# Marks of a graph kernel's scatter stage turned from broadcast numbers, sums' marks as fp32 comparisons, adds set between picks

## The chip, the cores and the metric

One core of one Trainium2 chip. The metric is the device time of one execution in microseconds; the kernel before was run three times.

## What is computed

Two layers of a graph network over 6250 nodes of 128 features and 100,000 edges (src, dst, two edge types). What matters here is the first layer:

```python
h = relu(layernorm(x))
h_i = h[src]; h_j = h[dst]
h_i_r = h_i * cos(theta_r[type]) + c_r
score = (h_i @ W) @ a1 + (h_i_r @ W_r) @ a2 + (h_j @ W) @ a3
e = exp(-leaky_relu(score, 0.2))
x += elu(segment_sum(e * (h_j @ W), src) / segment_sum(e, src))
```

The second layer adds, for each edge, a message of its source and type to the row of its destination. The edges come sorted by dst, and the first layer needs sums by src.

## The kernel before

The 100,000 edge records are laid in HBM (rec_d), with a place for each in an order sorted by blocks of 128 source nodes. The first layer then has two jobs.

**Scatter** (names ending in _a, 104 record groups of GA = 8 chunks of 128 edges, HA = 4 groups in a ring). SP loads the records. VectorE's `mark_records` (line 1068) takes the destination relative to the chunk's window (line 1072), compares it with the numbers 0 to 127 for all eight chunks at once (line 1074, a 128x1024 bf16 mark matrix `one_a`), and makes the row numbers `idx_a` (lines 1077 to 1081). PE's `turn_marks` (line 1597) transposes the eight matrices into bank 0, ScalarE's `copy_marks` (line 1356) copies them to `oneT_a`, PE's `pick_rows` (line 1606) multiplies them with the dense table in three bf16 parts, ScalarE's `copy_rows` copies the picked rows, and POOL writes them to HBM (rows_d) by eight indirect transfers (line 750).

**Sums** (names ending in _b, 180 sum groups g of CB = 6 blocks of 128 edges in source order; KT = 8 groups are a turn of the loop). SP reloads rows. ScalarE's `relative` makes the source numbers relative to their window; the marks `one_b` are made from them, for the first BESIDE = 120 groups by VectorE's `one_hot` (line 1146, one bf16 comparison of 128x768, line 1151), for the other 60 by POOL (line 763). PE's `turn_one_hot` (line 1659) transposes them, ScalarE copies, PE's `src_scores` (line 1671) makes the scores in banks 5 and 6, three blocks in each, and VectorE's `score` (line 1155) picks one number of each edge out of them with six instructions with accumulator (line 1162) and makes the leaky relu. ScalarE takes the exponential, VectorE's `cap` limits it, ScalarE's `weigh` (line 1419) weighs the marks, PE's `weighted_sums` (line 1686) forms the sums of three windows in bank 7, and VectorE's `add_sums` (line 1179) adds them to `acc`, each add linked to the one before it.

The order is written out by hand in each engine's `steps_of`, with an offset to the step g of the loop: marks of g+2, turn of g+1, cap and weighing of g-1, weighted sums of g-2, adds of g-3. PE's step is, in this order: turn g+1, scores g, weighted sums g-2, then in even steps the picks of a record group and in odd ones the turn of the next record marks. VectorE's step is: adds g-3, marks g+2, cap g-1, score g, in even steps the records. `weighted_sums` waits in

```python
pe.wait_ge(b_onew, g + 1)
since(pe, b_added, g)
```

where `b_added` counts groups whose three adds are done. The record groups 47 to 103 are picked beside the sums, one for every two sum groups. Line 1507 is the helper through which all matrix products go. `link` (line 471) puts a semaphore on an instruction and waits for it.

Of the kernel before, what the change touches and what calls it, by code (L numbers as in the profile page):

```python
# [96 lines left out]
def build(nc, x, src, dst, t100, t8, emb, w1, b1, w2, b2, c_r, W, W_r, a, w8, bias, out):  # L97
    with ExitStack() as ctx:
# [162 lines left out]

        one_b, oneT_b, one_a, oneT_a = ring_of(0, HO), ring_of(1, 2), ring_of(2, 2), ring_of(3, 2)
        w8_sb = work[:, 0:R8 * P].rearrange("p (r n) -> p r n", n=P)
# [113 lines left out]
        a_idx = sem("a_idx")  # L377
        a_one = sem("a_one")
        a_turned = sem("a_turned")
# [430 lines left out]
        def _(dve):  # L810
# [257 lines left out]
            def mark_records(i, j):  # L1068

                p, n = j % 2, i * HA + j  # L1070
                dve.wait_ge(a_rec[j], 16 * GA * (i + 1))
                link(v.tensor_tensor(rel_a[:, p, :], rec_a[:, j, :, F_DST], tab_w["d"][:, ds(n * GA, GA)], ALU.subtract))  # L1072
                since(dve, a_turned, n - 1)
                v.tensor_tensor(one_a[:, p, :, :], iota_cb[:, :].unsqueeze(1).to_broadcast([P, GA, P]),  # L1074
                                rel_a[:, p, :].unsqueeze(2).to_broadcast([P, GA, P]), ALU.is_equal).then_inc(a_one, 1)

                link(v.scalar_tensor_tensor(q_a[:, p, :], rel_a[:, p, :], -127.0, rel_a[:, p, :], ALU.add, ALU.mult))
                link(v.tensor_scalar(m_a[:, p, :], q_a[:, p, :], 0.0, OUT, ALU.is_gt, ALU.mult))
                since(dve, a_sent[j], 16 * GA * i)
                v.tensor_copy(rows_a[:, j, :, C_SRC:ROW], rec_a[:, j, :, F_SRC:F_TYPE + 1])  # L1080
                v.tensor_tensor(idx_a[:, j, :], m_a[:, p, :], rec_a[:, j, :, F_POS], ALU.add).then_inc(a_idx, 1)

            def mark_turn(i):
                steps.turn(i, 3 * HA, 7)
                for j in range(HA):
                    mark_records(i, j)
# [3 lines left out]

            steps.turn(0, 3 * HA, 7)
            mark_records(0, 0)
# [62 lines left out]
            def score(i, k):  # L1155

                p, g = k % 2, i * KT + k
                since(dve, b_wg, g - 1)
                for c in range(CB):
                    if c % GB == 0:  # L1160
                        dve.wait_ge(b_got[c // GB], g + 1)
                    last = v.scalar_tensor_tensor(junk_b[:, c, :], iota_c[:, 0:R], rows_b[:, k, c // QB, c % QB, C_TYPE:ROW],  # L1162
                                                  bank[5 + c // GB][:, (c % GB) * R:(c % GB + 1) * R],
                                                  ALU.is_equal, ALU.mult, accum_out=sel_b[:, p, c:c + 1])
                    if c == GB - 1:
                        last.then_inc(b_picked, 1)
                link(last)
# [10 lines left out]

            def add_sums(i, k):

                g = i * KT + k
                w = entries(ENG.DVE, "s", 1, g * GS, GS, NW - 1)
                dve.wait_ge(b_sum, g + 1)
                since(dve, b_added, g)
                for b in range(GB):
                    here = acc[:, ds(w[b], 1), :].rearrange("p o c -> p (o c)")
                    add = v.tensor_tensor(here, here, bank[7][:, b * ACC:(b + 1) * ACC], ALU.add)  # L1187
                    if b < GB - 1:
                        link(add)
                    else:  # L1190
                        add.then_inc(b_added, 1)

            def steps_of(i, ks=range(KT), beside=True):

                records = beside and not (isinstance(i, int) and not 0 <= i < BOTH - 1)
                steps.turn(i, 4 * KT + (3 * HA if records else 0), 1 if beside else BOTH + 1)
                for k in ks:
                    for d, make in ((ADD, add_sums), (MARK, one_hot), (CAP, cap), (0, score)):
                        to, slot = i + (k + d) // KT, (k + d) % KT
                        if isinstance(i, int):  # L1200
                            due = 0 <= to * KT + slot < (BESIDE if make is one_hot else SUMS)
                        else:
                            due = beside or make is not one_hot
                        if due:
                            make(to, slot)
                    if records and k % 2 == 0:
                        mark_records(ALONE + 1 + i, k // 2)
# [99 lines left out]
        def _(act):  # L1307
# [47 lines left out]

            def copy_marks(i, j):
# [4 lines left out]
                s.copy(oneT_a[:, p, :, :].rearrange("p j e -> p (j e)"), bank[0][:, :].bitcast(BF16)[:, 0:GA * P]).then_inc(a_oneT, 1)  # L1361

# [72 lines left out]
            def steps_of(i, ks=range(KT), beside=True):  # L1435
# [7 lines left out]
                for k in ks:  # L1443
                    j = AHEAD + k // 2
                    if k % 2 == 0 and records(k // 2) and not (isinstance(i, int) and i == 0 and k == 0):
                        copy_marks(ALONE + i + j // HA, j % HA)
                    if valid(CAP, k):
                        weight(i + (k + CAP) // KT, (k + CAP) % KT)
                    if valid(TURN, k):
                        copy_one_hot(i + (k + TURN) // KT, (k + TURN) % KT)  # L1450
                    if valid(NEAR, k):
                        relative(i + (k + NEAR) // KT, (k + NEAR) % KT, beside)
# [50 lines left out]
        def _(pe):  # L1503
# [285 lines left out]
```

## Time and profile before

| | us |
|---|---|
| median of 3 runs (2728.35 to 2730.56) | 2728.86 |
| the profiled execution | 2734.13 |
| its span | 2732.3 |

| engine | busy us | share of the span |
|---|---|---|
| PE | 1787.6 | 65% |
| DVE (VectorE) | 1685.8 | 62% |
| ACT (ScalarE) | 955.0 | 35% |
| POOL (GpSimd) | 1968.3 | 72% |

Scatter alone runs from about 135 to 611 us of the span, scatter beside sums from there to about 1306, sums alone to 1552; then come the layer's end, the messages, and from about 1690 the second layer's sums. In the rows below a time is in us from the start of the span, a mean in ns; PEld is PE's weight load, PEclk is the clock that TensorE was granted, as a share of 2.4 GHz. Behind a group's busy time and mean stands the idle time of the engine ahead of it and what ended it.

### The profile page before, as it was taken

Reading aid. Unit: us, or ns where it says so; the run is one execution under the profiler, and the core shown is the slowest. Engines: PE = TensorE matmul, PEld = TensorE weight load, DVE = VectorE, ACT = ScalarE, POOL = GpSimd, SP = SyncE. Lnnn points to the kernel's source line nnn. Section 1 sums busy time; section 2 is a strip of 40 time slices with the busy share of each in tenths; the row PEclk is TensorE's granted clock in tenths of the full one; section 3 lists DMA queues with packets and bytes.
Section 4 is the critical chain, followed back from the end, with each engine's and each line's share of the span. In section 5 each row is a group of like instructions: output and inputs, shape, how many; then the busy total and the mean of one; then the engine's idle time right before and its main releaser. Section 6 shows DMA issues by size and latency. Waiting matters only on the chain.

```text
span 2732.3 us, 62766 instructions
## 1 busy us (share of the span) xinstructions
PE 1787.6 (65%) x13921; PEld 1491.5 (55%) x13922; DVE 1685.8 (62%) x6702; ACT 955.0 (35%) x2685; POOL 1968.3 (72%) x2127
## 2 busy tenths in 40 slices
PE   2777654438888888888788577555555555555554
PEld 2555433327777777667677433555555555555554
DVE  6754451118777777777677675556565565565654
ACT  1622212217767777677788675000000000000000
POOL 0777777777777777777899611777777777777774
PEclk8865656559999999999999888777777777777766
DMA  3022222225444444443333345222222222222225
GB/s 88 20 57 66 52 63 53 54 68 133 115 114 116 117 117 112 112 123 104 88 107 105 91 182 212 55 55 54 55 55 54 55 54 54 55 55 54 55 54 80
DMA packets 397064, 226.26 MB, mean 83 GB/s; under 512 B 276854, under 2 KB 362896, under 8 KB 396970
## 3 DMA queue, kind: packets, MB, share of 16 engines
q1 hardware_dynamic: 344490, 119.28, 18.9%
q0 software_dynamic: 52480, 105.88, 14.1%
q8 instruction: 39, 0.64, 0.1%
q14 instruction: 55, 0.45, 0.1%
HBM read 140.75 MB, written 87.57 MB: 84 GB/s over the span
## 4 chain that ended last, share of the span: by engine, by line
PE 27%; issue 23%; DVE 19%; POOL 14%; DMA 6%; DVEq 4%; ACT 4%; SPq 2%; ACTq 0%; POOLq 0%
PE bank L1507 26%; POOL rows_d L750 12%; DMA rows_d<-area,idx_a 5%; DVE xs L1289 5%; DVE onehots L1162 4%; DVE area L1187 3%; ACT onehots L1425 3%; DVE onehots L1281 3%; DVEq L420 2%; POOL work L763 1%; DVEq L1187 1%; DVE cap_b L1177 1%; DVE sc_b L1168 1%; SPq L575 1%; PE bank L1668 1%
## 5 line engine op out<-in xcount | busy, mean ns | idle before, releaser
L750 POOL DMA_INDIRECT rows_d<-area,idx_a x832 | 917.3, 1103 | 261.8 <-issue 251.7
L801 POOL DMA_INDIRECT area<-msg_d,rec_c x808 | 763.8, 945 | 355.5 <-issue 348.2
L1507 PE MATMUL bank<-area,onehots 128*128 128x128 f32 x3232 | 574.5, 355 | 460.1 <-DVE onehots L1281 232.2
L1507 PEld LDWEIGHTS bank<-area,onehots 128*128 128x128 f32 x3232 | 545.8, 265 | 489.4 <-issue 485.3
L1507 PE MATMUL bank<-table,work 128*128 x5736 | 564.8, 229 | 35.2 <-issue 30.4
L1507 PEld LDWEIGHTS bank<-table,work 128*128 128x128 bf16 x5736 | 435.0, 99 | 160.5 <-issue 63.2
L1289 DVE TENSOR_TENSOR xs<-xs,bank 128x256 f32 x808 | 338.0, 418 | 225.7 <-PE bank L1507 109.9
L1425 ACT ACTIVATE onehots<-work,cap_b 128x128 f32<-128x128 bf16 x1080 | 334.8, 392 | 103.9 <-DVE cap_b L1177 98.6
L1507 PE MATMUL bank<-xs,onehots 128*128 128x130 f32 x2160 | 296.3, 289 | 101.0 <-DVE area L1187 100.4
L1281 DVE TENSOR_SCALAR onehots<-table,rel_c 128x256 f32<-128x256 f32 x808 | 248.5, 368 | 145.8 <-PE bank L1507 140.0
L1507 PEld LDWEIGHTS bank<-xs,onehots 128*128 128x128 f32 x2160 | 265.7, 197 | 117.1 <-issue 96.8
L1162 DVE SCALAR_TENSOR_TENSOR onehots<-iota_c,xs,bank 128x100 bf16<-128x100 f32 x1080 | 271.4, 312 | 14.8 <-PE bank L1507 13.6
L1187 DVE TENSOR_TENSOR area<-area,bank 128x130 f32 x540 | 157.0, 291 | 159.4 <-issue 92.9
L763 POOL TENSOR_SCALAR work<-iota_cb,rel_b 128x128 bf16<-128x128 bf16 x360 | 209.2, 601 | 19.7 <-issue 11.9
L1361 ACT COPY work<-bank 128x1024 bf16<-128x1024 bf16 x104 | 105.5, 1014 | 283.9 <-PE bank L1603 276.6
L1080 DVE COPY area<-rec_a 128x16 f32<-128x16 f32 x104 | 22.3, 214 | 293.2 <-DMA rows_d<-area,idx_a 290.8
L1603 PE MATMUL bank<-identb,work 128*128 128x128 bf16 x832 | 82.5, 259 | 182.6 <-DVE work L1074 175.2
L1417 ACT COPY work<-bank 128x768 bf16<-128x768 bf16 x180 | 143.7, 798 | 121.3 <-PE bank L1668 120.5
L1603 PEld LDWEIGHTS bank<-identb,work 128*128 128x128 bf16 x832 | 66.5, 117 | 192.0 <-DVE work L1074 165.2
L1370 ACT COPY area<-bank 128x387 f32<-128x387 f32 (+1 forms) x312 | 125.0, 440 | 74.6 <-PE bank L1507 52.7
L1074 DVE TENSOR_TENSOR work<-iota_cb,rel_a 128x1024 bf16<-128x1024 bf16 x104 | 127.4, 1225 | 5.4 <-DVE rel_a L1072 0.2
L1408 ACT ACTIVATE rel_b<-xs,tab_w_s 128x2 f32<-128x2 f32 x540 | 121.4, 294 | 16.5 <-DMA xs<-rows_d 16.5
(217 smaller groups left out, 1589.1 us busy)
## 6 DMA issues: line engine op xcount, KB each, us to landing
xs<-rows_d SPq DMA_DIRECT2D x540, 132.0 KB
msg_d<-area SPq DMA_DIRECT2D x49, 512.0 KB, 2.6
rec_a<-rec_d SPq DMA_DIRECT2D x832, 2.5 KB
rows_d<-area,idx_a POOLq DMA_INDIRECT x832
rec_c<-rec_d SPq DMA_DIRECT2D x808, 2.5 KB
area<-msg_d,rec_c POOLq DMA_INDIRECT x808
out_x<-xs SPq DMA_DIRECT2D x1, 3072.0 KB
xs<-in_x SPq DMA_DIRECT2D x6, 448.0 KB, 6.4
```

What stands on the lines that cost most here:

```text
L750: nc.gpsimd.indirect_dma_start(out=rows_d[0:E + (PARTS - 1) * TAIL, :], out_offset=bass.IndirectOffsetOnAxis(ap=idx_a[:, j, c:c + 1], axis=0),
L763: last = nc.gpsimd.tensor_scalar(one_b[:, k % HO, c, :], iota_cb[:, :], rel_b[:, k % 2, c // QB, c % QB:c % QB + 1], None, ALU.is_equal)
L801: nc.gpsimd.indirect_dma_start(out=msg_c[:, g, j, :], out_offset=None, in_=msg_d[:, :], in_offset=bass.IndirectOffsetOnAxis(ap=rec_c[:, g, ...
L1074: v.tensor_tensor(one_a[:, p, :, :], iota_cb[:, :].unsqueeze(1).to_broadcast([P, GA, P]), rel_a[:, p, :].unsqueeze(2).to_broadcast([P, GA, ...
L1162: last = v.scalar_tensor_tensor(junk_b[:, c, :], iota_c[:, 0:R], rows_b[:, k, c // QB, c % QB, C_TYPE:ROW], bank[5 + c // GB][:, (c % GB) ...
L1187: add = v.tensor_tensor(here, here, bank[7][:, b * ACC:(b + 1) * ACC], ALU.add)
L1281: last = v.tensor_scalar(one_c[:, g % (HC // 2), j, :], wide[:, :], rel_c[:, g, j:j + 1], None, ALU.is_equal)
L1289: link(v.tensor_tensor(here, here, bank[2 * g + j // 2][:, j % 2 * WIDE:(j % 2 + 1) * WIDE], ALU.add))
L1417: s.copy(oneT_b[:, k % 2, :, :].rearrange("p j e -> p (j e)"), bank[4][:, :].bitcast(BF16)[:, 0:CB * P]).then_inc(b_oneT, 1)
L1425: last = s.activation(onew_b[:, p, c, :], one_b[:, k % HO, c, :], ACT.Copy, scale=cap_b[:, p, c:c + 1])
L1507: return t_.matmul(o, l, r, start=start, stop=stop)
L1603: last = t_.transpose(bank[0][:, :].bitcast(BF16)[:, c * P:(c + 1) * P], one_a[:, j % 2, c, :], identb[:, :])
```

## The change

In the scatter stage VectorE makes no mark matrices any more. PE transposes each chunk's column of relative numbers, now bf16, broadcast over 128 columns; ScalarE takes |row number - x| out of the bank and in a second pass relu(1 - that), which is 1 where they agree and 0 elsewhere. The marks for the sums are six fp32 comparisons instead of one bf16 comparison, while VectorE makes them. VectorE's step becomes: marks g+2, load of the window numbers, cap g-1, first add of g-3, picks of the first half of g, second add, picks of the second half, third add, the rest of the score, the records.

```diff
-        rel_a = sb("rel_a", [P, 2, GA])
+        rel_a = sb("rel_a", [P, 2, GA], BF16)
...
# mark_records
-                link(v.tensor_tensor(rel_a[:, p, :], rec_a[:, j, :, F_DST], tab_w["d"][:, ds(n * GA, GA)], ALU.subtract))
                 since(dve, a_turned, n - 1)
-                v.tensor_tensor(one_a[:, p, :, :], iota_cb[:, :].unsqueeze(1).to_broadcast([P, GA, P]),
-                                rel_a[:, p, :].unsqueeze(2).to_broadcast([P, GA, P]), ALU.is_equal).then_inc(a_one, 1)
+                v.tensor_tensor(rel_a[:, p, :], rec_a[:, j, :, F_DST], tab_w["d"][:, ds(n * GA, GA)],
+                                ALU.subtract).then_inc(a_rel, 1)
+                dve.wait_ge(a_rel, n + 1)
...
# one_hot of VectorE
-                v.tensor_tensor(one_b[:, k % HO, :, :], iota_cb[:, :].unsqueeze(1).to_broadcast([P, CB, P]),
-                                rel_b[:, k % 2, :, :].rearrange("p b q -> p (b q)").unsqueeze(2).to_broadcast([P, CB, P]),
-                                ALU.is_equal).then_inc(b_one, 1)
+                for c in range(CB):
+                    last = v.tensor_scalar(one_b[:, k % HO, c, :], iota_c[:, :], rel_b[:, k % 2, c // QB, c % QB:c % QB + 1],
+                                           None, ALU.is_equal)
+                last.then_inc(b_one, 1)
...
+            def pick_scores(i, k, half):
+
+                p, g = k % 2, i * KT + k
+                if half == 0:
+                    since(dve, b_wg, g - 1)
+                dve.wait_ge(b_got[half], g + 1)
+                for c in range(half * GB, (half + 1) * GB):
                     last = v.scalar_tensor_tensor(junk_b[:, c, :], iota_c[:, 0:R], rows_b[:, k, c // QB, c % QB, C_TYPE:ROW],
...
# steps_of of VectorE, in place of the loop over add_sums, one_hot, cap, score
+                    if valid(k, MARK, BESIDE) and (beside or isinstance(i, int)):
+                        one_hot(*place(k, MARK))
+                    if adding:
+                        w = windows_of(*place(k, ADD))
+                    if valid(k, CAP):
+                        cap(*place(k, CAP))
+                    if adding:
+                        to, slot = place(k, ADD)
+                        g = to * KT + slot
+                        dve.wait_ge(b_sum, g + 1)
+                        since(dve, b_added, g)
+                        added = steps.put(add_block(w, 0))
+                    if scoring:
+                        pick_scores(i, k, 0)
+                    if adding:
+                        steps.after(added)
+                        added = steps.put(add_block(w, 1))
+                    if scoring:
+                        picked = pick_scores(i, k, 1)
+                    if adding:
+                        steps.after(added)
+                        add_block(w, 2).then_inc(b_added, 1)
+                    if scoring:
+                        score(i, k, picked)
...
# ScalarE, in place of the one copy in copy_marks
+            def distances(i, j):
...
+                s.activation(dist_a[:, p, :, :].rearrange("p j e -> p (j e)"), bank[0][:, :].bitcast(BF16)[:, 0:GA * P],
+                             ACT.Abs, bias=iota_p[:, 0:1], scale=-1.0).then_inc(a_dist, 1)
+
+            def make_marks(i, j):
...
+                s.activation(oneT_a[:, p, :, :].rearrange("p j e -> p (j e)"), dist_a[:, p, :, :].rearrange("p j e -> p (j e)"),
+                             ACT.Relu, bias=ones[:, 0:1], scale=-1.0).then_inc(a_oneT, 1)
...
# turn_marks of PE
-                pe.wait_ge(a_one, n + 1)
-                since(pe, a_oneT, n)
+                pe.wait_ge(a_rel, n + 1)
+                since(pe, a_dist, n)
...
-                    last = t_.transpose(bank[0][:, :].bitcast(BF16)[:, c * P:(c + 1) * P], one_a[:, j % 2, c, :], identb[:, :])
+                    last = t_.transpose(bank[0][:, :].bitcast(BF16)[:, c * P:(c + 1) * P],
+                                        rel_a[:, j % 2, c:c + 1].to_broadcast([P, P]), identb[:, :])
```

In ScalarE's step `distances` stands where `copy_marks` stood, ahead of the exponential, and `make_marks` behind the copy of the sums' turned marks. PE's order of steps is unchanged.

## Rows read from the trace of the kernel before

**Rows 1.** Busy time of the engines by stretch (us, PE's granted clock, DMA share, GB/s)
```profile
1000.00:1100.00 100.00, 83.90 (x897) 71.70 (x897) 79.11 (x378) 70.94 (x222) 78.98 (x70) 0.97 0.44 116
1380.00:1440.00 60.00, 53.24 (x571) 44.35 (x570) 44.90 (x287) 52.96 (x175) 55.25 (x96) 1.00 0.38 108
1800.00:1900.00 100.00, 57.38 (x320) 54.54 (x320) 59.83 (x180) 0.00 (x0) 75.62 (x81) 0.73 0.27 55
```

**Rows 2.** Line 750 by itself: durations in ns, min/median/max
```profile
L750 POOL DMA_INDIRECT rows_d<-area,idx_a x832: 971/972/2228, 135.8 to 1305.4; - x167
```

**Rows 3.** Groups of POOL, 130 to 611 us and 611 to 1307 us
```profile
L750 POOL DMA_INDIRECT rows_d<-area,idx_a x360 | 366.0, 1017 | 117.9 <-issue 108.5 <-ACT area L1370 9.2 <-DVE idx_a L1081 0.3
...
L750 POOL DMA_INDIRECT rows_d<-area,idx_a x473 | 552.3, 1168 | 144.2 <-issue 143.6 <-ACT rel_b L1408 0.3 <-DVE idx_a L1081 0.3
```

**Rows 4.** Timeline, VectorE and POOL, 902 to 906 us (start, duration, x count)
```profile
902.74 1.16 DVE L1187 TENSOR_TENSOR area<-area,bank 128x130 f32 x3 [0.52 <-issue]
...
903.81 0.95 DVE L1151 TENSOR_TENSOR work<-iota_cb,rel_b 128x768 bf16<-128x768 bf16 x1
903.95 1.66 POOL L750 DMA_INDIRECT rows_d<-area,idx_a  x1 [0.30 <-issue]
```

**Rows 5.** Costliest groups of the whole execution, forms kept apart
```profile
L801 POOL DMA_INDIRECT area<-msg_d,rec_c x808 | 763.8, 945 | 355.5 <-issue 348.2 <-PE bank L1507 5.2 <-DMA rec_c<-rec_d 2.1
...
L1281 DVE TENSOR_SCALAR onehots<-table,rel_c 128x256 f32<-128x256 f32 x808 | 248.5, 368 | 145.8 <-PE bank L1507 140.0
...
L1074 DVE TENSOR_TENSOR work<-iota_cb,rel_a 128x1024 bf16<-128x1024 bf16 x104 | 127.4, 1225 | 5.4 <-DVE rel_a L1072 0.2
...
L1361 ACT COPY work<-bank 128x1024 bf16<-128x1024 bf16 x104 | 105.5, 1014 | 283.9 <-PE bank L1603 276.6 <-issue 7.1
```

**Rows 6.** Timeline of PE, a pair in the shared stretch
```profile
904.04 1.58 PE L1507 MATMUL bank<-xs,onehots 128*128 128x130 f32 x12 [1.05 <-DVE area L1187]
...
905.45 2.79 PE L1507 MATMUL bank<-table,work 128*128 x24
...
908.27 0.49 PE L1668 MATMUL bank<-identb,work 128*128 128x128 bf16 x6
...
909.02 1.41 PE L1507 MATMUL bank<-table,work 128*128 x18 [0.26 <-issue]
...
911.47 1.58 PE L1507 MATMUL bank<-xs,onehots 128*128 128x130 f32 x12 [1.03 <-DVE area L1187]
...
912.88 0.61 PE L1603 MATMUL bank<-identb,work 128*128 128x128 bf16 x8
...
913.66 1.27 PE L1507 MATMUL bank<-table,work 128*128 x18
```

**Rows 7.** Timeline of PE and VectorE, sums alone
```profile
1323.23 1.46 PE L1507 MATMUL bank<-table,work 128*128 x18
...
1324.28 0.32 DVE L1162 SCALAR_TENSOR_TENSOR onehots<-iota_c,xs,bank 128x100 bf16<-128x100 f32 x1 [0.55 <-PE bank L1507]
...
1324.52 0.31 DVE L1162 SCALAR_TENSOR_TENSOR onehots<-iota_c,xs,bank 128x100 bf16<-128x100 f32 x1
1324.53 1.57 PE L1507 MATMUL bank<-xs,onehots 128*128 128x130 f32 x12
...
1326.07 0.51 PE L1668 MATMUL bank<-identb,work 128*128 128x128 bf16 x6
```

**Rows 8.** Timeline of PE: first and last record picks, last scores
```profile
618.27 3.32 PE L1507 MATMUL bank<-table,work 128*128 x24 [0.39 <-issue]
...
1270.56 2.97 PE L1507 MATMUL bank<-table,work 128*128 x24
...
1538.57 1.25 PE L1507 MATMUL bank<-table,work 128*128 x18
```

**Rows 9.** Timeline of PE, the last sums; under it that stretch's busy time and clock
```profile
1548.09 2.94 PE L1507 MATMUL bank<-xs,onehots 128*128 128x130 f32 x12 [1.45 <-DVE area L1187]
...
1548.10:1551.00 2.90, 2.90 (x12) 2.62 (x12) 0.00 (x0) 0.00 (x0) 0.00 (x0) 0.50 0.00 0
```

More of the change, by code:

```diff
@@ L260, in ring_of @@
             return work[:, at:at + SIZES[n]].bitcast(BF16).rearrange("p (h s e) -> p h s e", h=h, e=P)
-        one_b, oneT_b, one_a, oneT_a = ring_of(0, HO), ring_of(1, 2), ring_of(2, 2), ring_of(3, 2)
+        one_b, oneT_b, dist_a, oneT_a = ring_of(0, HO), ring_of(1, 2), ring_of(2, 2), ring_of(3, 2)
         w8_sb = work[:, 0:R8 * P].rearrange("p (r n) -> p r n", n=P)
@@ L377, in build @@
         a_idx = sem("a_idx")
-        a_one = sem("a_one")
+        a_rel = sem("a_rel")
+        a_dist = sem("a_dist")
         a_turned = sem("a_turned")
@@ L1083, in mark_turn @@
             def mark_turn(i):
-                steps.turn(i, 3 * HA, 7)
+                steps.turn(i, 2 * HA, 7)
                 for j in range(HA):
@@ L1089, in sums_table @@
                 make_table(1 + t, tot[f"s{t}"], TAIL, KS[t], KD + sum(KS[:t]), NW, -P, EDGES[t], ROWS[t])
-            steps.turn(0, 3 * HA, 7)
+            steps.turn(0, 2 * HA, 7)
             mark_records(0, 0)
@@ L1150, in one_hot, with score @@
                 since(dve, b_onew, g + 1 - HO)
-                v.tensor_tensor(one_b[:, k % HO, :, :], iota_cb[:, :].unsqueeze(1).to_broadcast([P, CB, P]),
-                                rel_b[:, k % 2, :, :].rearrange("p b q -> p (b q)").unsqueeze(2).to_broadcast([P, CB, P]),
-                                ALU.is_equal).then_inc(b_one, 1)
-            def score(i, k):
+                for c in range(CB):
[3 more added lines that the diff above has]
+            def pick_scores(i, k, half):
                 p, g = k % 2, i * KT + k
[L1158 to L1161, printed above, removed]
+                if half == 0:
+                    since(dve, b_wg, g - 1)
+                dve.wait_ge(b_got[half], g + 1)
+                for c in range(half * GB, (half + 1) * GB):
                     last = v.scalar_tensor_tensor(junk_b[:, c, :], iota_c[:, 0:R], rows_b[:, k, c // QB, c % QB, C_TYPE:ROW],
-                                                  bank[5 + c // GB][:, (c % GB) * R:(c % GB + 1) * R],
+                                                  bank[5 + half][:, (c % GB) * R:(c % GB + 1) * R],
                                                   ALU.is_equal, ALU.mult, accum_out=sel_b[:, p, c:c + 1])
-                    if c == GB - 1:
-                        last.then_inc(b_picked, 1)
-                link(last)
+                if half == 0:
+                    last.then_inc(b_picked, 1)
+                else:
+                    return steps.put(last)
+            def score(i, k, picked):
+                p, g = k % 2, i * KT + k
+                steps.after(picked)
                 link(v.scalar_tensor_tensor(sc_b[:, p, :], sel_b[:, p, :], c_all[:, 0:1],
@@ L1177, in cap, with windows_of @@
                 v.tensor_scalar(cap_b[:, p, :], wg_b[:, p, :], TOP, None, ALU.min).then_inc(b_cap, 1)
[L1179 to L1191, printed above, removed]
+            def windows_of(i, k):
+                return entries(ENG.DVE, "s", 1, (i * KT + k) * GS, GS, NW - 1)
@@ L1193, in steps_of, with add_block, place, valid @@
+            def add_block(w, b):
+                here = acc[:, ds(w[b], 1), :].rearrange("p o c -> p (o c)")
+                return v.tensor_tensor(here, here, bank[7][:, b * ACC:(b + 1) * ACC], ALU.add)
             def steps_of(i, ks=range(KT), beside=True):
                 records = beside and not (isinstance(i, int) and not 0 <= i < BOTH - 1)
-                steps.turn(i, 4 * KT + (3 * HA if records else 0), 1 if beside else BOTH + 1)
-                for k in ks:
[L1198 to L1205, printed above, removed]
+                steps.turn(i, 4 * KT + (2 * HA if records else 0), 1 if beside else BOTH + 1)
+                def place(k, d):
+                    return i + (k + d) // KT, (k + d) % KT
+                def valid(k, d, end=SUMS):
+                    return not isinstance(i, int) or 0 <= i * KT + k + d < end
+                for k in ks:
+                    adding, scoring = valid(k, ADD), valid(k, 0)
+                    if valid(k, MARK, BESIDE) and (beside or isinstance(i, int)):
[22 more added lines that the diff above has]
+                        score(i, k, picked)
@@ L1445, in steps_of @@
                     if k % 2 == 0 and records(k // 2) and not (isinstance(i, int) and i == 0 and k == 0):
-                        copy_marks(ALONE + i + j // HA, j % HA)
+                        distances(ALONE + i + j // HA, j % HA)
                     if valid(CAP, k):
@@ L1450, in steps_of @@
                         copy_one_hot(i + (k + TURN) // KT, (k + TURN) % KT)
+                    if k % 2 == 0 and records(k // 2) and not (isinstance(i, int) and i == 0 and k == 0):
+                        make_marks(ALONE + i + j // HA, j % HA)
                     if valid(NEAR, k):
```

7 lines of the change are left out of this document (5 added, 2 removed).

## The prediction

> **What bounds the kernel now.** I read the busy time by stretch first, then the costliest groups, then the timeline of single steps. [rows 1] are three stretches: the one in which records are scattered and sums are formed side by side, the one with sums alone, and the last stage, which the change doesn't touch. In the first, PE is busy 84% and POOL 79%, in the second PE 89% and POOL 92%. The reader should see that two engines are nearly full in each, and that PE's granted clock goes with its load: 0.97 and 1.00 there, 0.73 where PE is busy 57%.
>
> POOL issues 832 scatter transfers, and the median one takes 0.972 us [rows 2]. The mean is 1.017 in the 360 before 611 us and 1.168 in the 473 behind them [rows 3]: 360 x 0.045 = 16 and 473 x 0.196 = 93 us are stretch, 109 together. [rows 4] show a stretched one: VectorE's 768-wide mark comparison runs from 903.81 to 904.76, the transfer started at 903.95 takes 1.66 instead of 0.97, 0.69 more, and the comparison ended 0.81 after its start. Both of that comparison's inputs lie in SBUF. So I put 107 us down to the marks of both kinds (lines 1074 and 1151), 14 of them before 611 us, where POOL alone sets the pace; the other 2 I leave to comparisons that stay. Removing them is the change's visible gain. Does POOL's pace then still decide? That depends on PE.
>
> **PE's round now.** For a pair of sum groups g, g+1 and one record group PE does: scores of g, weighted sums of g-2, picks of the records, turn; scores of g+1, weighted sums of g-1, record turn, turn [rows 6]. From the start of scores to the start of sums are 2.45 us (909.02 to 911.47), of which PE idles about 1.05, waiting for VectorE's adds. From first record picks (618.27) to last (1270.56) are 56 pairs: 11.65 us each [rows 8]. With sums alone, sums follow scores after 1.30 us (1323.23 to 1324.53), without a wait [rows 7]: the adds of g-3 are done before the scores of g end.
>
> **The change, part by part.**
>
> (a) *Adds between the picks.* It looks like a mere filling of link waits on VectorE, but adds it a wait on PE. Bank 7 holds one group of sums, so PE may start the sums of g-2 only when all three adds of g-3 are done. VectorE did these before it looked at the scores of g. Now the second stands behind three picks of g and the third behind all six, and picks need the scores of g. PE issues those scores immediately ahead of the sums of g-2. Queued behind the waiting sums on PE are the record picks, the next turn and the next scores; nothing else can fill the hole.
> Its length, from [rows 7]: scores start at S; a pick that had waited for them starts at S + 1.05 (1323.23 to 1324.28). Picks start 0.24 apart (1324.28, 1324.52). Adds without a link between them: of three linked ones the second starts 0.43 after the first, the third 0.43 later, and the next instruction 0.20 after that (902.74 + 0.86 = 903.60, next 903.81) [rows 4]; so I take 0.20 for the middle add. Three picks 0.72, add 0.20, three picks 0.72: the last add starts at S + 2.69, takes 0.29, and PE starts 0.14 after an add's end (902.74 + 1.16 = 903.90, sums at 904.04) [rows 4, 6]. Sums at S + 3.12, which I round down to 3.11, as the first pick may start a little sooner. Scores themselves end near S + 1.3, so PE idles 1.8 us in every step.
> Sums alone: 3.11 + 1.54 (1324.53 to 1326.07) + 0.75 (turn to scores, as 908.27 to 909.02) = 5.40 us per group at full clock [rows 6, 7]. A group is 36 matmuls (6 turns, 18 scores, 12 halves of sums), so the 571 of the 60 us from 1380 are 15.9 groups of 3.8 us [rows 1]; in them POOL was busy 55.3, ScalarE 53.0: 3.5 and 3.3 per group, neither is the bound any more.
> Shared stretch: scores to sums 3.11; sums to next 1.41 (911.47 to 912.88); picks 2.82; turn to scores 0.75: 8.09. Odd step: 3.11 + 1.41 + 0.78 (record turn and turn, 912.88 to 913.66) = 5.30 [rows 6]. A pair takes 13.4 us where it took 11.65.
>
> (b) *Marks turned from broadcast numbers.* VectorE loses 104 x 1.224 us [rows 5]. PE's eight transposes stay eight of the same shape; I price the broadcast source at nothing (both ends: 0, or 0.05 each, 0.4 us in an odd step). ScalarE has a second pass of 128x1024: the first costs 1.014 [rows 5], for the second I take 1.05, an estimate from it. It is busy 71 of 100 us at a pair per 11.65, 8.3 us per pair; 9.4 of 13.4 is cover enough. The record picks need the second pass some 4.5 us after the even step's scores begin, and it can be done by 3. If that cover failed, PE would wait up to 1 us per pair, 57 us.
>
> (c) *fp32 comparisons for the sums' marks.* Six of 128 columns for one of 0.95. The 256-wide form with a pointer costs 248.5 / 808 = 0.307 [rows 5], so each is between 0.15 and 0.31; I take 0.20, 1.2 us per group. VectorE is busy 79% of 11.65, 9.2 us per pair; it becomes 9.2 - 1.2 + 0.5 = 8.5, at most 9.9, of 13.4: hidden. Do they stretch POOL's transfers? Those of the last stage run beside the 256-wide form all the time and have a mean of 0.945 us [rows 5]: no.
> The Trainium skill, SBUF — State Buffer, "Who interferes with whom", has it that comparisons with a scalar can enter a two-port mode that shuts GpSimd out, that tensor_tensor with two SBUF inputs shuts out only GpSimd's reads, and that it was seen not to stall the issue of transfers. By that, the change would put a stretch where there was none. [rows 4] and the mean of 0.945 say the contrary in both halves; as POOL is not the bound in my sum, the sum would be the same by either.
>
> (d) *Waits moved.* The record numbers now wait for an earlier turn before they are made, which is long past. Window numbers load ahead of the cap: 0.5 us of VectorE's queue (902.74 has it as idle), off the path in both. SP's queue is not passed by anything, and POOL only loses stretch.
>
> **The sum at full clock.** Before 611 us: -14. Shared: 56 x (13.40 - 11.65) = +98. From the last record picks (1270.56) to the last scores (1538.57) were 268 us [rows 8]; now 3.6 to the first scores and 66 steps of 5.40 = 360: +92. The last sums follow their scores later by 1: +1. Together +177.
>
> **The clock.** PE's work per pair is 84% of 11.65, 9.8 us, and stays so in 13.4; alone it is 53.24/15.9 = 3.35 in 5.40. Both stretches then lie, in load, between the last stage with its 0.73 and today's shared one with 0.97 [rows 1]. As an estimate I put the clock between them in proportion, 0.87 and 0.77: 26% and 46% of the time at the lower of the two levels, 1.2 GHz. What this costs: the sums take 2.94 us at clock 0.50 against 1.58 [rows 6, 9], record picks 3.32 near it against 2.79 [rows 6, 8]. Per group alone 5.40 + 1.4 = 6.8, per pair 13.4 + 2 x 1.4 + 0.5 = 16.8 (rounded up for the turns). Mixed: 1 / (0.54/5.40 + 0.46/6.8) = 5.97, and 1 / (0.74/13.4 + 0.26/16.8) = 14.15. Then 56 x 2.50 = +140; 3.6 + 66 x 5.97 - 268 = +130; with -14 and +1: **+257**. The profiled execution took 2734.1, of which 2732.3 are the span; the sum gives 2991 against it. The median of the three runs is 5.3 lower, so the forecast for a median is 2986.
>
> **Rivals.**
> - *The clock holds.* The idle pieces are short, and gaps of 1.0 leave 0.97 today. Then 2729 + 177 = 2906. Chance 0.22. The Trainium skill, TensorE: Matmul & The Clock Gate, "Why this matters for your kernels", warns of long pauses between bursts of matmuls only; by it this would be the case. Against it: the less loaded a stretch of [rows 1], the lower its clock.
> - *The clock is low nearly throughout.* 56 x 5.15 = 288, and 66 x 6.8 + 3.6 - 268 = 184: 2729 + 288 + 184 - 13 = 3188. Chance 0.07.
> - *Faster.* Place: POOL's pace, the price of a transfer without its stretch. If the third add came early enough for a pair to need under 11.65 us, every further tenth would be POOL's gain, down to 8 x (0.97 + 0.30 between transfers) = 10.2: 2729 - 107 = 2622. For: the stretch is real, and PE's bare work, 9.8, fits into 10.2. Against: PE's list has scores, then sums, with no lead between them. 0.07.
> - *The change does not do what it says:* the fp32 comparisons shut POOL out as the old marks did, and the later adds cost nothing, since PE waits for VectorE already: 2729, chance 0.02.
> - *A second cost on top* (ScalarE's second pass reaches the picks, the broadcast turn is slower): 2986 + 57 + 56 x 0.4 = 3065. 0.07.
>
> My forecast keeps 0.55. Its own range is 2940 to 3050 (the clock 0.05 higher or lower in both stretches). The range 2885 to 3080 adds the case with the clock held, with 0.1 us less per step in 178 steps, and the second cost; it leaves out the faster case, the one of no effect and the low clock, 0.16 together. A measurement of this kernel tells 0.2%, about 5 us, from no change. Faster 0.07, within 0.2% 0.02, slower 0.91.
>
> **What would show it.** Scores to weighted sums 3.1 us at full clock in both stretches, with PE's idle time ahead of the sums put down to VectorE's add; 13.4 to 14.2 us per pair, 5.4 to 6 per group alone; POOL's transfers with a mean near 0.98, and POOL waiting for ScalarE's copies; TensorE's granted clock between 0.75 and 0.9. Wrong would be: pairs at 10.2 us, transfers still over 1.05, or the sums starting under 2 us after the scores.

## The result, and the profile after

| | us |
|---|---|
| median after (4 runs, 2894.69 to 2902.84) | 2898.47 |
| median before, same chip (4 runs, 2728.35 to 2730.56) | 2728.77 |
| ratio | 1.0621 [1.0603, 1.0640] |
| the profiled execution after, its span | 2902.84, 2901.0 |

The change costs 170 us. The forecast was 2986, its range 2885 to 3080. Line numbers have moved: the helper of line 1507 is now 1547, the adds are 1193, the sums' marks 1152, ScalarE's two passes 1385 and 1393.

First the busy time by stretch, as in [rows 1]; columns: window, its length, then busy us of PE, PEld, DVE, ACT, POOL with their instructions, TensorE's granted clock, DMA share, GB/s. The first line is the shared stretch, the second sums alone.

```profile
620.00:1400.00 780.00, 541.31 (x5581) 488.76 (x5581) 456.10 (x2848) 509.09 (x1451) 422.19 (x435) 0.88 0.35 94
1432.00:1700.00 268.00, 164.28 (x2164) 155.60 (x2161) 164.33 (x1100) 194.51 (x668) 206.16 (x355) 1.00 0.32 90
```

No engine is near full any more: PE 69% and 61%, POOL 54% and 77%. An order in which each waits for another has taken the place of two full engines. The page's costliest groups say who waits (busy us, mean ns, idle time ahead and what ended it):

```profile
L751 POOL DMA_INDIRECT rows_d<-area,idx_a x832 | 810.0, 974 | 496.2 <-issue 486.1
...
L1547 PE MATMUL bank<-xs,onehots 128*128 128x130 f32 x2160 | 338.9, 316 | 350.6 <-DVE area L1193 318.7
```

The transfers have come down to a mean of 974 ns, the median of [rows 2], from the 1017 and 1168 of [rows 3]: the marks of [rows 4] are gone. Over all 832 transfers that is 917.3 us before and 810.0 after, the 107 of the forecast. But PE idles 351 us ahead of weighted sums, 319 of them until an add of VectorE has ended. In the shared stretch alone, the same group before (620 to 1260) and after (620 to 1400), first before, then after:

```profile
L1507 PE MATMUL bank<-xs,onehots 128*128 128x130 f32 x1308 | 180.9, 290 | 88.5 <-DVE area L1187 88.3
```
```profile
L1547 PE MATMUL bank<-xs,onehots 128*128 128x130 f32 x1296 | 223.8, 337 | 229.2 <-DVE area L1193 200.8 <-ACT onehots L1463 25.8 <-issue 2.6
```

One step with sums alone, from the timeline of PE and VectorE (start, duration; in brackets the idle time ahead and what ended it), to be held against [rows 7]:

```profile
1551.19 0.50 PE L1709 MATMUL bank<-identb,work 128*128 128x128 bf16 x6
...
1551.53 0.98 PE L1547 MATMUL bank<-table,work 128*128 x18
...
1552.13 0.32 DVE L1163 SCALAR_TENSOR_TENSOR onehots<-iota_c,xs,bank 128x100 bf16<-128x100 f32 x1 [0.34 <-PE bank L1547]
...
1552.85 0.28 DVE L1193 TENSOR_TENSOR area<-area,bank 128x130 f32 x1
...
1553.77 0.28 DVE L1193 TENSOR_TENSOR area<-area,bank 128x130 f32 x1
...
1554.20 1.58 PE L1547 MATMUL bank<-xs,onehots 128*128 128x130 f32 x12 [1.70 <-DVE area L1193]
...
1555.62 0.50 PE L1709 MATMUL bank<-identb,work 128*128 128x128 bf16 x6
...
1555.95 1.11 PE L1547 MATMUL bank<-table,work 128*128 x18
```

Scores start at 1551.53, picks follow in threes with an add behind each three, and the third add (1553.77, done 1554.05) lets PE start the sums at 1554.20: 2.67 us after the scores, where it was 1.30. All of PE's list behind the sums moves with them.

The time by stage, between the same instructions of both traces:

| stage | before | after | change | forecast |
|---|---|---|---|---|
| up to the first record picks | 618.27 | 602.34 | -15.9 | -14 |
| 56 pairs of the shared stretch | 652.3 | 812.4 | +160.1 | +140 |
| last record picks to last scores | 268.0 | 295.9 | +27.9 | +130 |
| from there to the span's end | 1193.7 | 1190.4 | -3.4 | +1 |

The first and last record picks after, and the last scores, are these rows of PE's timeline (before: [rows 8]):

```profile
602.34 3.33 PE L1547 MATMUL bank<-table,work 128*128 x24 [0.33 <-issue]
...
1414.73 2.52 PE L1547 MATMUL bank<-table,work 128*128 x24
...
1710.64 0.97 PE L1547 MATMUL bank<-table,work 128*128 x18
```

### The profile page after: what moved, and what is told of

Same layout as the page of the kernel before. It is cut to its first block, busy times and chain, and to the rows that moved or that the text cites. A ratio compares the mean times of both kernels' runs of the same rounds, so it can differ in the third digit from the quotient of the medians.

```text
span 2901.0 us, 63347 instructions
## 1 busy us (share of the span) xinstructions
PE 1761.4 (61%) x13921; PEld 1517.3 (52%) x13922; DVE 1587.5 (55%) x7198; ACT 1058.6 (36%) x2789; POOL 1861.1 (64%) x2127
## 4 chain that ended last, share of the span: by engine, by line
PE 43%; issue 21%; DVE 18%; POOL 8%; ACT 3%; DVEq 2%; SPq 2%; DMA 2%; ACTq 0%; POOLq 0%
PE bank L1547 40%; POOL rows_d L751 8%; DVE onehots L1163 6%; DVE xs L1314 4%; DVE onehots L1306 3%; DVE area L1193 2%; PE bank L1709 2%; ACT onehots L1463 1%; PE bank L1643 1%; DMA rows_d<-area,idx_a 1%; SPq L576 1%; DVEq L421 1%; DVEq L1314 1%; PE bank L1621 0%; SPq L517 0%
## 5 line engine op out<-in xcount | busy, mean ns | idle before, releaser
L751 POOL DMA_INDIRECT rows_d<-area,idx_a x832 | 810.0, 974 | 496.2 <-issue 486.1
L1547 PE MATMUL bank<-xs,onehots 128*128 128x130 f32 x2160 | 338.9, 316 | 350.6 <-DVE area L1193 318.7
L1547 PE MATMUL bank<-table,work 128*128 x5736 | 500.1, 233 | 24.6 <-issue 16.6
L1547 PEld LDWEIGHTS bank<-xs,onehots 128*128 128x128 f32 x2160 | 303.2, 221 | 373.4 <-issue 247.4
L1547 PEld LDWEIGHTS bank<-table,work 128*128 128x128 bf16 x5736 | 414.0, 103 | 101.6 <-issue 43.4
L1163 DVE SCALAR_TENSOR_TENSOR onehots<-iota_c,xs,bank 128x100 bf16<-128x100 f32 x1080 | 284.8, 313 | 181.8 <-PE bank L1547 181.6
L1385 ACT ACTIVATE work<-bank,iota_p 128x1024 bf16<-128x1024 bf16 x104 | 115.7, 1113 | 348.2 <-PE bank L1643 347.7
L1455 ACT COPY work<-bank 128x768 bf16<-128x768 bf16 x180 | 143.1, 795 | 268.0 <-PE bank L1709 257.9
L1152 DVE TENSOR_SCALAR work<-iota_c,rel_b 128x128 bf16<-128x128 f32 x720 | 156.5, 297 | 77.8 <-issue 36.8
L1643 PE MATMUL bank<-identb,rel_a 128*128 128x128 bf16 x832 | 87.4, 268 | 162.1 <-DVE rel_a L1074 153.2
L1643 PEld LDWEIGHTS bank<-identb,rel_a 128*128 128x128 bf16 x832 | 71.5, 123 | 171.6 <-DVE rel_a L1074 143.2
```

Of the source, the lines that this page charges most:

```text
L751: nc.gpsimd.indirect_dma_start(out=rows_d[0:E + (PARTS - 1) * TAIL, :], out_offset=bass.IndirectOffsetOnAxis(ap=idx_a[:, j, c:c + 1], axis=0),
L1152: last = v.tensor_scalar(one_b[:, k % HO, c, :], iota_c[:, :], rel_b[:, k % 2, c // QB, c % QB:c % QB + 1], None, ALU.is_equal)
L1455: s.copy(oneT_b[:, k % 2, :, :].rearrange("p j e -> p (j e)"), bank[4][:, :].bitcast(BF16)[:, 0:CB * P]).then_inc(b_oneT, 1)
L1547: return t_.matmul(o, l, r, start=start, stop=stop)
```

## The experiments

Theory 1: the third add behind the six picks is a wait for PE, and it is the whole loss. Rivals: a second cost on top (ScalarE's second pass, the six comparisons); the clock as the carrier of the loss. Ratios are to the kernel before on the same chip; 0.001 is 2.7 us. In the stage columns, "pair" is first to last record picks over 56 (before 11.65, after 14.51) and "alone" last record picks to last scores (before 268.0, after 295.9).

**The order of the adds, alone and taken back.** First the change with the old order in VectorE's step. The old order differs in three things: the adds stand together again, and both the marks of g+2 and the cap of g-1 stand behind them:

```diff
                 for k in ks:
+                    for d, make in ((ADD, add_sums), (MARK, one_hot), (CAP, cap), (0, score)):
...
-                        added = steps.put(add_block(w, 0))
...
-                        added = steps.put(add_block(w, 1))
...
-                        add_block(w, 2).then_inc(b_added, 1)
```


> The changed kernel with VectorE's step as it was before (adds of g-3, linked, then marks, cap, score), so with turned numbers and fp32 comparisons but without adds between picks. Theory 1 (PE waits for the third add, and that is the whole loss): PE's scores to weighted sums fall back from 3.4 us to at most 2.4 beside the records and 1.3 alone; POOL's transfers stay near 0.974 us and a pair goes to 10.2 to 11 us; 2620 to 2680 us. Theory 2 (the loss is the second pass of ScalarE, six comparisons instead of one and VectorE's longer loop): still above 2800. Theory 3 (both together make it): between 2700 and 2800.

Then the kernel before with the change's order in VectorE's step and nothing else. The adds go between the picks, and the marks and the cap stand ahead of the first add, as in the change:

```diff
-                    for d, make in ((ADD, add_sums), (MARK, one_hot), (CAP, cap), (0, score)):
...
+                        added = steps.put(add_block(w, 0))
...
+                        added = steps.put(add_block(w, 1))
...
+                        add_block(w, 2).then_inc(b_added, 1)
```

> The kernel before with the adds between the picks alone; marks of both kinds are made as before. Theory 1: 2.7 us from scores to sums and 4.4 us per group alone, some 14 us per pair; 2850 to 2910 us, with VectorE's pause at each turn of its loop back at 1.1 us. Theory 2: 2720 to 2740, as an add between picks costs nothing in itself. Theory 3: about 2800.

Then the change with its third add between the two halves of the picks:

```diff
-                        added = steps.put(add_block(w, 0))
+                        link(add_block(w, 0))
+                        added = steps.put(add_block(w, 1))
...
-                        added = steps.put(add_block(w, 1))
+                        add_block(w, 2).then_inc(b_added, 1)
...
-                    if adding:
-                        steps.after(added)
-                        add_block(w, 2).then_inc(b_added, 1)
```


> The changed kernel with the first two adds linked ahead of the picks and the third between the halves of the picks, so that three picks and not six stand ahead of it. Theory 1: the way from scores to sums shrinks by 0.8 to 0.9 us per step: alone POOL's 3.8 us per group set the pace again, beside the records a pair takes 12 to 12.8; 2750 to 2800 us. Theory 2: no change against the changed kernel, 2880 to 2900.

And the dose raised: all three adds, linked, behind all six picks.

```diff
-                        added = steps.put(add_block(w, 0))
+                        pass
...
-                    if adding:
-                        steps.after(added)
-                        added = steps.put(add_block(w, 1))
...
-                        steps.after(added)
+                        link(add_block(w, 0))
+                        link(add_block(w, 1))
                         add_block(w, 2).then_inc(b_added, 1)
```


> The changed kernel with all three adds, linked, behind all six picks. Theory 1 (each tenth between scores and the third add's end is a tenth of PE's step): scores to sums alone 2.67 + 0.66 = 3.33 us (0.6 to the first pick, six picks 1.44, two linked adds 0.86, the third 0.29, 0.14 to PE), 178 steps: 2895 + 117, so 2990 to 3030 us. If the wait for the adds were not PE's path, 2890 to 2910.

| | ratio | pair | alone | scores to sums, alone (median) |
|---|---|---|---|---|
| adds first | 0.9906 [0.9890, 0.9923] | 11.65 | 257.8 | 1.3 |
| third add in the middle | 1.0189 [1.0172, 1.0206] | 12.97 | 261.0 | 2.07 |
| the change | 1.0621 [1.0603, 1.0640] | 14.51 | 295.9 | 2.68 |
| order alone, on the kernel before | 1.0655 [1.0637, 1.0672] | 14.29 | 298.1 | 2.68 |
| all adds behind | 1.1588 [1.1569, 1.1607] | 16.58 | 430.0 | 3.65 |

The way from scores to sums follows the place of the last add at every step. Taken back, the rest of the change is 0.9% faster than before; alone, the order costs 6.6%. So the order of VectorE's step makes the loss. How much of it is the third add itself? The third add in the middle, the change and all adds behind differ in nothing but the adds: from the middle to the place it has in the change, the third add costs 0.0432, 118 us. The other 77 us between adds first and the middle (0.0283) go with three picks ahead of the third add and with the marks and the cap moved ahead together; no kernel here parts these. (Against the kernel before, the third add in the middle loses nothing with sums alone; its loss is all in the pairs, on top of the comparisons' own below.)

Adds first took 2709 us. That is not the 2620 to 2680 that I expected if the third add were the whole loss, but lies in the 2700 to 2800 of the case that the order and the rest share the loss. The experiments below find the share of the rest: the comparisons and ScalarE's second pass hold up the kernel once the adds don't.

The last line missed what I expected for it by over 130 us, and shows what the clock does when the hole gets larger still. The windows of that kernel, shared and alone:

```profile
900.00:1400.00 500.00, 332.56 (x3097) 309.91 (x3096) 267.70 (x1589) 284.46 (x810) 233.01 (x239) 0.79 0.31 81
1600.00:1850.00 250.00, 161.65 (x1404) 153.72 (x1404) 110.49 (x702) 129.74 (x431) 136.32 (x234) 0.76 0.24 64
```
and one step of its PE with sums alone:
```profile
1701.82 0.85 PE L1707 MATMUL bank<-identb,work 128*128 128x128 bf16 x6
1702.46 1.20 PE L1545 MATMUL bank<-table,work 128*128 x18
1706.03 2.64 PE L1545 MATMUL bank<-xs,onehots 128*128 128x130 f32 x12 [2.37 <-DVE area L1193]
```

Pauses of 2.37 us go with 0.76, where the change's pauses of 1.70 leave 1.00. The sums take 2.64 us here, near the 2.94 of clock 0.50 in [rows 9]. A step took (430.0 - 3.6) / 66 = 6.46 us in the mean, and 5.51 in those seven of the 64 whose sums took 1.6 us. So about 1 us of every step is the clock, more than the 0.57 that my prediction had put down to it in the change. Not all of PE's pause is the adds: with sums alone (1542 to 1956), 54 of its 147 us ahead of the sums end with ScalarE's weighed marks. The Trainium skill, TensorE: Matmul & The Clock Gate, "Why this matters for your kernels", warns of long pauses between bursts. By that rule neither kernel would lose clock; the 1.70 agrees with it, the 2.37 doesn't, and there the measurement decides.

**The marks of the records alone**, on the kernel before; the sums' marks stay one wide bf16 comparison and the adds stay first:

```diff
-                    last = t_.transpose(bank[0][:, :].bitcast(BF16)[:, c * P:(c + 1) * P], one_a[:, j % 2, c, :], identb[:, :])
+                    last = t_.transpose(bank[0][:, :].bitcast(BF16)[:, c * P:(c + 1) * P],
+                                        rel_a[:, j % 2, c:c + 1].to_broadcast([P, P]), identb[:, :])
...
+            def distances(i, j):
...
+            def make_marks(i, j):
```

> The kernel before with the records' marks turned from broadcast numbers and ScalarE's two passes alone; the sums' marks are one wide bf16 comparison, adds as before. Theory 1 (each kind of mark stretches POOL's transfers, about 60 us by line 1074 and 45 by line 1151): mean transfer 1.02 to 1.04 us, 2665 to 2690 us, if PE and VectorE can follow. Theory 2 (ScalarE's second pass holds up PE's record picks by some 0.7 us per pair, and that sets the pace once POOL is quicker): record picks start 2.1 us after the weighted sums instead of 1.4; 2700 to 2720 us.

Ratio 0.9745 [0.9729, 0.9762], 70 us faster than before; pair 10.88. POOL's transfers in its shared stretch (620 to 1200), and before them the same group in the kernel before (620 to 1260):

```profile
L750 POOL DMA_INDIRECT rows_d<-area,idx_a x434 | 508.6, 1172 | 132.3 <-issue 132.0 <-DVE idx_a L1081 0.3
```
```profile
L751 POOL DMA_INDIRECT rows_d<-area,idx_a x428 | 450.4, 1052 | 130.4 <-issue 130.1 <-DVE idx_a L1081 0.3
```

Busy and idle time add up to the stretch in both (641 of 640, 581 of 580), and the idle pieces are the 0.30 between two transfers. So POOL set the pace before, at 8 x (1.172 + 0.305) = 11.8 per pair, and sets it here at 8 x (1.052 + 0.305) = 10.9. The gain of the change is real, and its other two parts bury it.

**The six comparisons alone**, on the kernel before, and taken out of the change:

```diff
-                v.tensor_tensor(one_b[:, k % HO, :, :], iota_cb[:, :].unsqueeze(1).to_broadcast([P, CB, P]),
-                                rel_b[:, k % 2, :, :].rearrange("p b q -> p (b q)").unsqueeze(2).to_broadcast([P, CB, P]),
-                                ALU.is_equal).then_inc(b_one, 1)
+                for c in range(CB):
+                    last = v.tensor_scalar(one_b[:, k % HO, c, :], iota_c[:, :], rel_b[:, k % 2, c // QB, c % QB:c % QB + 1],
+                                           None, ALU.is_equal)
+                last.then_inc(b_one, 1)
```


> The kernel before with the six fp32 comparisons alone. Theory 1: POOL's stretch behind the 768-wide comparison goes (about 40 of 109 us), POOL still sets the pace: 2680 to 2700 us. Theory 2 (comparisons and a longer loop cost time): 2740 to 2790, with pauses of VectorE of 3 us at each turn of its loop.

> The changed kernel with the one wide bf16 comparison for the sums' marks. Theory A (six comparisons a step make VectorE's loop long enough for a pause of 3 us instead of 1.1 at each of its 14 turns): pauses back near 1.1 us, POOL's stretch partly back but off the path, 2860 to 2885 us. Theory B (the pauses have another cause or lie beside other waits): pauses of 3 us stay, or go without gain; 2890 to 2905.

Alone they give 1.0118 [1.0101, 1.0135], +32 us, the second of the two cases that I had expected: 12.39 per pair, +41 in the 56, and 10 less afterwards. Taken out of the change (1.0573 [1.0544, 1.0601] instead of 1.0621) they give back some 13, between the two cases that I had expected, with 14.16 per pair: the adds' wait covers the rest. Their own time is 0.21 us each. What my prediction did not have stands where VectorE's loop turns, once in eight steps. The first line is of the kernel before, the second of the comparisons alone, the third of the change:

```profile
844.09 1.16 DVE L1187 TENSOR_TENSOR area<-area,bank 128x130 f32 x3 [1.08 <-issue]
```
```profile
861.46 1.16 DVE L1188 TENSOR_TENSOR area<-area,bank 128x130 f32 x3 [4.01 <-issue]
```
```profile
886.84 1.27 DVE L1152 TENSOR_SCALAR work<-iota_c,rel_b 128x128 bf16<-128x128 f32 x6 [3.16 <-issue]
```

The pause at the turn grows from 1.1 to between 3.6 and 4.0 us, and to between 2.9 and 3.3 in the change. The loop of the shared stretch turns 12 times; some 2.6 us more each time are 32 of the 41 us. Where the other 9 go was not looked for. The next experiment makes half of the groups' marks the wide way, so that the comparisons add 20 instructions to a turn and not 40; the adds stand first:

```diff
+                if k % 2:
+                    v.tensor_tensor(one_b[:, k % HO, :, :], iota_cb[:, :].unsqueeze(1).to_broadcast([P, CB, P]),
...
+                    return
```


> The kernel of e1 with six fp32 comparisons in even steps and the wide bf16 comparison in odd ones: 20 instructions fewer in a turn of VectorE's loop. If the pause grows with every instruction, it is near 2 us; if the loop has outgrown a store, it is 1.1 or 3. Time between e1 and e5, POOL's mean transfer near 1.0 us.

Ratio 0.9773 [0.9757, 0.9789], and the pause is back at 1.08:

```profile
863.87 1.16 DVE L1193 TENSOR_TENSOR area<-area,bank 128x130 f32 x3 [1.08 <-issue]
```

So the pause does not grow with every instruction: nothing for the first 20, some 2.6 us for the next 20. The page's line of one DMA queue moves with it (packets, MB, share), here for the half and for the full set (adds first):

```profile
q14 instruction: 55, 0.45, 0.1%
```
```profile
q14 instruction: 116, 0.95, 0.1%
```

The kernels with the long pause have 116 or 117 packets, those without it 55 or 56. That the pause is instructions being fetched again is argued from this, not shown.

**Does the type matter to POOL?** The record marks alone; of the two inputs of the sums' wide comparison the numbers 0 to 127 are now fp32 in place of bf16, the other was fp32 already:

```diff
-                v.tensor_tensor(one_b[:, k % HO, :, :], iota_cb[:, :].unsqueeze(1).to_broadcast([P, CB, P]),
+                v.tensor_tensor(one_b[:, k % HO, :, :], iota_c[:, :].unsqueeze(1).to_broadcast([P, CB, P]),
```


> The kernel of e5 with its one wide comparison reading fp32 numbers instead of bf16 ones; still two inputs in SBUF and one instruction. If it is two inputs in SBUF that hold POOL up, the mean transfer stays at 1.02 us and the time at 2660 to 2668. If it is the 16-bit type, it falls to 0.975 and the time to 2620 to 2645.

Ratio 0.9747 [0.9731, 0.9763]: nothing changed. The page's group of the transfers, and rows of its timeline:

```profile
L751 POOL DMA_INDIRECT rows_d<-area,idx_a x832 | 847.5, 1019 | 261.7 <-issue 250.4
...
900.06 0.95 DVE L1151 TENSOR_TENSOR work<-iota_c,rel_b 128x768 bf16<-128x768 f32 x1
900.52 1.33 POOL L751 DMA_INDIRECT rows_d<-area,idx_a  x1 [0.30 <-issue]
902.16 0.97 POOL L751 DMA_INDIRECT rows_d<-area,idx_a  x1 [0.30 <-issue]
```

The transfer that begins inside the comparison is stretched as in [rows 4]: the comparison ends 0.49 after its start and it takes 0.36 longer, there 0.81 and 0.69. The mean is 1.019 with the fp32 comparison, 1.020 with the bf16 one and 0.974 with six comparisons that have one SBUF matrix and a pointer. So it isn't the type. Whether it is the second SBUF input or the width of one instruction (768 columns for 128) no kernel here tells; the 256-wide comparison with a pointer of [rows 5] goes with 0.945. The Trainium skill, SBUF — State Buffer, "Who interferes with whom", has it that such a comparison does not stall the issue of transfers. The 1.33 and the two means differ from that, and the measurement decides.

**ScalarE's second pass.** In the change with adds first, PE waits for it:

```profile
953.84 3.12 PE L1523 MATMUL bank<-table,work 128*128 x24 [0.39 <-ACT work L1369]
```

Three kernels have `make_marks` ahead of the copy of the sums' turned marks: adds first; the record marks alone; the half-wide form.

```diff
-                    if valid(TURN, k):
-                        copy_one_hot(i + (k + TURN) // KT, (k + TURN) % KT)
...
+                    if valid(TURN, k):
+                        copy_one_hot(i + (k + TURN) // KT, (k + TURN) % KT)
```


> The kernel of e1 with ScalarE's second pass ahead of its copy of the sums' turned marks instead of behind it. If that pass holds up PE's record picks, they start 1.4 us after the weighted sums again instead of 2.17 and 20 to 40 us go: 2670 to 2690. If VectorE's step is the bound in e1, nothing changes: 2705 to 2712.

> The kernel of e5 (turned numbers alone) with ScalarE's second pass ahead of its copy of the sums' turned marks. POOL has no pause in e5, so PE's 0.4 us a pair for the pass should be hidden behind POOL: no change, 2660 to 2668. If PE set the pace, 2640 to 2655.

> The kernel of e7 (fp32 comparisons in even steps only) with the early second pass: POOL's transfers at 0.989 us leave it room down to 10.33 us per pair, and the pass no longer holds PE. If nothing else is late, 2640 to 2660; if VectorE's step is the bound, 2665 to 2672.

The ratios are 0.9848 [0.9831, 0.9864] (0.9906 with the old place), 0.9744 [0.9724, 0.9764] (0.9745) and **0.9658** [0.9642, 0.9674] (0.9773). So the pass reaches the picks where PE sets the pace and costs 16 to 31 us; with the record marks alone POOL sets it, and the move gives nothing (it wins 8 us in the pairs and waits them out with sums alone, 265.9 for 257.8; POOL's last transfer starts at 1236.5 for 1237.5). The last kernel, 2639.41 us, is the best of all. POOL and PE in its shared stretch (620 to 1180):

```profile
L751 POOL DMA_INDIRECT rows_d<-area,idx_a x431 | 426.5, 990 | 135.0 <-issue 131.0 <-DVE idx_a L1081 4.0
```
```profile
L1528 PE MATMUL bank<-xs,onehots 128*128 128x130 f32 x1283 | 168.7, 281 | 34.6 <-DVE area L1193 34.6
```

POOL is at its pace again, 426.5 + 135.0 of 560, 10.49 per pair, and PE's wait for the adds is 35 us where the kernel before had 88.

## Where the prediction was right, and which of its steps missed

**Adds between the picks: the mechanism held.** PE's hole ahead of the sums, put down to VectorE's add, is what every experiment on the order shows, and it turned the 26 us that the rest gains (adds first) into a loss of 170.

**Its length was mis-sized.** I had 3.11 us from scores to sums; alone it is 2.67. The chain behind the first pick is as forecast (picks 0.72, add 0.21, picks 0.71, add and release 0.43). The term that failed is the first: a waiting pick starts 0.60 after the scores (1551.53 to 1552.13), not the 1.05 of [rows 7]. There the scores took 1.46; with PE idle ahead of the sums they take 0.98. In the same way the turn is followed by scores after 0.34, not 0.75, and sums by the turn after 1.42, not 1.54. A step alone is 4.42 where I summed 5.40. Rows of a full engine gave the lengths for one that waits, and all of them were too long.

**The clock.** I put it between full and light load in proportion, 0.87 shared and 0.77 alone. Shared it is 0.88. Alone it is 1.00 with PE busy 61%: the proportion is no rule. These two misses are the 102 us of the stage alone: 66 x (5.97 - 4.42), of which 0.98 a step is the length and 0.57 the clock. The kernel with all adds behind shows that the fall exists, one hole size further on.

**The shared stretch came out longer than my sum**, 14.51 per pair and not 14.15, although its clock was right and its bare chain shorter: the timeline has steps with 2.69 from scores to sums (scores at 1010.90, sums at 1013.59). The mean from scores to sums is about 3.35. Two things that I had priced at nothing are in it. One is the loop's pause: 12 turns with some 2 us more than before are 0.4 per pair; with wide comparisons in their place the change has 14.16. The other is in the even steps (timeline of the change):

```profile
1015.65 1.11 ACT L1385 ACTIVATE work<-bank,iota_p 128x1024 bf16<-128x1024 bf16 x1 [0.42 <-PE bank L1643]
1015.73 0.88 PEld L1547 LDWEIGHTS bank<-table,work 128*128 128x128 bf16 x18
1015.78 0.97 PE L1547 MATMUL bank<-table,work 128*128 x18
...
1016.66 0.20 ACT L1471 ACTIVATE wg_b<-lr_b 128x6 f32<-128x6 f32 x1
...
1016.89 0.17 DVE L1184 TENSOR_SCALAR cap_b<-wg_b 128x6 f32<-128x6 f32 x1 [1.30 <-ACT wg_b L1471]
1017.07 0.29 DVE L1193 TENSOR_TENSOR area<-area,bank 128x130 f32 x1
...
1019.34 0.91 PE L1547 MATMUL bank<-xs,onehots 128*128 128x130 f32 x6 [2.59 <-DVE area L1193]
```

The cap of g-1 now stands ahead of the adds and waits for ScalarE's exponential, which is queued behind the records' first pass, which waits for PE's record turn. VectorE idles 1.30 us ahead of the cap, and the sums come 3.56 after the scores. Over the stretch (620 to 1260 before, 620 to 1400 after) this wait has grown from 1 us to 96:

```profile
L1177 DVE TENSOR_SCALAR cap_b<-wg_b 128x6 f32<-128x6 f32 x110 | 18.2, 166 | 1.0 <-ACT wg_b L1433 1.0
```
```profile
L1184 DVE TENSOR_SCALAR cap_b<-wg_b 128x6 f32<-128x6 f32 x107 | 26.9, 251 | 96.4 <-ACT wg_b L1471 96.4
```

A later cap also means later weighed marks: 26 of PE's 229 idle us ahead of the sums end with ScalarE and not with an add. That the cap costs the pairs time is argued from these rows; no kernel here moves it alone. In part (d) I had priced the window numbers, and had not asked what the cap, moved ahead of the adds, waits for.

**Marks and comparisons.** Before the first picks the stretch was worth 16 us against a forecast of 14, and the transfers' mean is 0.974. ScalarE's second pass is covered within the change, as I said. The comparisons are not quite: their own time is, but the pause at the loop's turn comes with them, and they cost 13 us. With the cover gone the two cost up to 31 and 44 us (0.0161, record marks alone to adds first), against my bound of 57 for the first and of nothing for the second. One sign that I named can't be read: of POOL's 496 idle us 486 are put down to issue, so the profile does not say whether they are waits for ScalarE's copies.

**The total** came out 88 us too high (257 for 169) because errors of opposite sign met: 102 too much in the stage alone, 20 too little in the shared one, and 6 in the rest. The rival "the clock holds" comes nearest with its 2906, but by mixed errors too: its clock held in one stretch of two, and its step alone was 5.40 as well.

What stays open: why the scores run shorter when PE has waited, what the pause at the loop's turn consists of, and how the 77 us divide among the first picks ahead of the third add, the marks and the cap.

## What to carry to other kernels

Before you put work between two waits, ask who waits for that work: adds of an earlier group that free a bank belong ahead of anything that waits for PE's newer results. Take the lengths for a forecast from rows in which the engine is as loaded as it will be, and bound the clock by both levels instead of drawing a line between them. When a change has three parts, time them one by one: here one part gained 2.6%, and was buried by the others.

## What the runs showed of the hardware that I had not expected

- A 768-wide VectorE comparison with two SBUF inputs stretches a transfer issued meanwhile, with the numbers 0 to 127 in fp32 (1.33, mean 1.019) as in bf16 (1.66, mean 1.020); six 128-wide ones with one matrix and a pointer don't (0.974).
- The pause at the turn of VectorE's loop is 1.08 us with comparisons that add 20 instructions to a turn, and 2.9 to 4.1 with 40.
- PE idle for 1.70 us in every 4.42 kept a granted clock of 1.00; idle for 2.1 to 2.5 in every 6.46 it had 0.76.
